# Keys copied ahead of the gate's second half, and a first batch with its own form buffers, later score tiles and paired splats

### What is the reference?

```python
# scan, per batch; decay = exp(-exp(w)) * (0.5 + 0.5 * gate)
num = fwd(ek * v) + bwd(ek * v) - ek * v + euk * v
den = fwd(ek) + bwd(ek) - ek + euk
h = sigmoid(r) * num / den * (0.8 + 0.2 * gate)
# attention, per batch and head
std = softmax(q @ k.T / sqrt(D)) @ v
# splats: affinities of q and k to 8 positions a head
radial = exp(-dist2 * inv2s2); directional = exp(-(dist2 - proj**2) * inv2s2)
aff = (1 - ds) * radial + ds * directional
w = qa @ diag(amplitudes) @ ka.T; w = w / sum(w)
out = (1 - blend) * std @ Wo + blend * (w @ v) @ Wo
x = x + out
x = x + scan2(x, fside) @ binarized(W).T + bias
```

### Which lines change?

`copy_keys` of the next batch goes ahead of the second half of the gate in ScalarE's program. In batch 0 the form of side 1 (keys) gets two quarters of `ratio` of its own, and no longer waits for the affinities of side 0. Score tiles of batch 0's second group begin in step 2 in place of step 1, so that as many tiles lie in one step fewer. The key-value product comes one step later (17 for 16). The splats of batch 0 are mixed two at the end of group 2 and two at the end of group 3, in place of three and one. The decays of batches 2 and 3 are set up in steps 4 and 14 in place of 8 and 16.

```diff
--- before.py
+++ after.py
@@ -107,7 +107,7 @@
 WINDOWS += [[("qk", b + 1, g, 7 + 5 * g, 5) for g in range(G)] + [("v", b + 1, 0, 27, 5)] for b in range(1, B - 1)] + [[]]
 
 
-FORMS_AT, KEYS_AT, KV_AT = (4, 6), 15, 16
+FORMS_AT, KEYS_AT, KV_AT = (4, 6), 15, 17
 
 
 def window_at(b, now):
@@ -123,9 +123,7 @@
 
 
     first, last = 2, STEPS - 2
-    if b == g == 0:
-        first = 1
-    elif g == 0 or (b == B - 1 and g == G - 1):
+    if (g == 0 and b > 0) or (b == B - 1 and g == G - 1):
         return []
     if not first <= step <= last:
         return []
@@ -141,7 +139,7 @@
 
 def splats_at(b, g):
 
-    return ((), (), (0, 1, 2), (3,))[g] if b == 0 else (g,)
+    return ((), (), (0, 1), (2, 3))[g] if b == 0 else (g,)
 
 
 def unit_order():
@@ -330,7 +328,9 @@
         wf_nat = ratio
 
 
-        def forms_of(b):
+        def forms_of(b, side=0):
+            if b == 0 and side:
+                return ratio[:, 0], ratio[:, 1]
             return (ratio[:, 2], ratio[:, 3]) if b == 0 else (squares_2[:, 0], squares_2[:, 1])
 
         def ka_of(b):
@@ -1062,11 +1062,12 @@
                 act.wait_ge(use.full, use.before + 1)
                 if side == 0 and b:
                     act.wait_ge(last.full, last.before + 1)
-                least(act, aff_done, m)
-                nc.scalar.activation(forms_of(b)[1], use.mem[:, 1, :], ACT.Square, bias=npd_col).then_inc(proj_sq, 1)
+                if b:
+                    act.wait_ge(aff_done, m)
+                nc.scalar.activation(forms_of(b, side)[1], use.mem[:, 1, :], ACT.Square, bias=npd_col).then_inc(proj_sq, 1)
 
             def affinities(b, side):
-                dist, perp = forms_of(b)
+                dist, perp = forms_of(b, side)
                 act.wait_ge(perp_done, b * 2 + side + 1)
                 nc.scalar.activation(dist, dist, ACT.Exp, scale=ninv_col)
                 nc.scalar.activation(perp, perp, ACT.Exp, scale=ninv_col).then_inc(aff_exp, 1)
@@ -1152,9 +1153,10 @@
                 slot_passed(ends[3])
                 second_gate(b, 0)
                 slot_passed(ends[4])
+                if ahead:
+                    copy_keys(b + 1)
                 second_gate(b, 1)
                 if ahead:
-                    copy_keys(b + 1)
                     copy_v(b + 1, 1)
                     splat_values(b + 1)
                 slot_passed(ends[5])
@@ -1379,7 +1381,7 @@
 
             def affinities_begun(b, side):
 
-                m, (dist, perp) = b * 2 + side, forms_of(b)
+                m, (dist, perp) = b * 2 + side, forms_of(b, side)
                 use = unit_use("form", b, side)
                 dve.wait_ge(proj_sq, m + 1)
                 nc.vector.tensor_scalar(dist, use.mem[:, 0, :], psq_col, 0.0, ALU.add, ALU.max).then_inc(use.free, 1)
@@ -1503,8 +1505,8 @@
                                 splat_values(0)
                             if now == KV_AT + 1:
                                 divide_queries(0)
-                            if now == STEPS or now == 2 * STEPS:
-                                setup_decays(1 + now // STEPS)
+                            if now in (4, 14):
+                                setup_decays(2 + now // 14)
                         if s == STEPS - 1 and (ahead or g < G - 2):
                             split(b, g + 2)
                     combine(b, g)
```

### What does the profiler show before the change?

How to read it: one execution, slowest core, us unless ns; L and a number is a source line. 1 busy time by engine, 2 the same in 40 slices (tenths; PEclk the granted TensorE clock), 3 DMA queues, 4 the chain that set the end, 5 groups by cost and what they waited for, 6 DMA issues and landing times. The chain is left out here.

```text
span 811.7 us, 8646 instructions
## 1 busy us (share of the span) xinstructions
PE 682.7 (84%) x2970; PEld 297.9 (37%) x2970; DVE 589.4 (73%) x846; ACT 425.6 (52%) x611; POOL 89.5 (11%) x75
## 2 busy tenths in 40 slices
PE   1368879798989987899988988799989987898996
PEld 1234433233333444333333345333333344333244
DVE  3898787977767768877967678876967777655623
ACT  3456445546544553856564553855564552644643
POOL 3143020100000111110000111110000010000000
PEclk9988999889989999999999999999999999899999
DMA  9311240304030500232240410231230410133011
GB/s 259 145 52 46 58 118 13 92 0 105 27 78 27 130 26 15 78 91 55 50 105 27 118 39 14 79 90 33 59 91 14 105 39 1 52 78 79 1 40 52
DMA packets 64475, 52.39 MB, mean 65 GB/s; under 512 B 8240, under 2 KB 49456, under 8 KB 64432
## 3 DMA queue, kind: packets, MB, share of 16 engines
q1 hardware_dynamic: 53728, 47.37, 22.6%
q10 hardware_dynamic: 10704, 4.47, 2.1%
HBM read 22.33 MB, written 4.19 MB: 33 GB/s over the span
## 5 line engine op out<-in xcount | busy, mean ns | idle before, releaser
L1432 DVE TENSOR_REDUCE maxima<-scratch 128x1 f32<-128x512 f32 x256 | 170.3, 684 | 90.9 <-PE scratch L686 87.3
L1114 ACT ACTIVATE probs<-unit 128x1024 f32<-128x1024 f32 x128 | 130.2, 1021 | 146.7 <-PE unit L703 131.2
L686 PE MATMUL scratch<-stack 96*128 96x512 f32 x256 | 131.1, 537 | 32.5 <-DVE maxima L1432 16.3
L719 PE MATMUL mix_v<-probs,v_sb 128*32 128x512 f32 x512 | 140.2, 628 | 9.7 <-ACT probs L1114 8.9
L722 PE MATMUL mix_s<-probs,sum_w 128*32 128x512 f32 x512 | 140.2, 628 | 0.0
L562 POOL TENSOR_TENSOR num<-num,kt_sb 128x512 f32<-128x512 f32 x32 | 49.7, 1553 | 596.4 <-DVE num L1294 596.4
L703 PE MATMUL unit<-stack 97*128 97x512 f32 x256 | 102.9, 486 | 6.9 <-ACT v_sb L1054 2.6
L686 PEld LDWEIGHTS scratch<-stack 96*128 96x128 f32 x256 | 48.8, 192 | 137.0 <-DVE maxima L1432 65.5
L703 PEld LDWEIGHTS unit<-stack 97*128 97x128 f32 x256 | 44.6, 196 | 66.7 <-issue 47.4
L635 PE MATMUL unit<-wv_sb,h_all 128*128 128x512 f32 x128 | 67.2, 624 | 0.0
L623 PE MATMUL unit<-h_all,wq_sb 128*128 128x512 f32 x104 | 58.7, 647 | 4.5 <-DVE ratio L1385 2.4
(11 more groups left out here) (191 smaller groups left out, 1017.2 us busy)
## 6 DMA issues: line engine op xcount, KB each, us to landing
stack<-parts SPq DMA_DIRECT2D x192, 128.0 KB, 2.4
f_in<-in_fside_BxSxS SPq DMA_DIRECT2D x32, 256.0 KB, 2.9
x_in<-in_x SPq DMA_DIRECT2D x16, 256.0 KB, 3.4
x_res<-in_x SPq DMA_DIRECT2D x16, 256.0 KB, 2.7
out<-x ACTq DMA_DIRECT2D x16, 256.0 KB, 2.4
wq_sb<-in_L_attn_Wq SPq DMA_DIRECT2D x1, 1024.0 KB, 6.2
wk_sb<-in_L_attn_Wk SPq DMA_DIRECT2D x1, 1024.0 KB, 8.1
ratio<-in_L_ffn_weight SPq DMA_DIRECT2D x1, 1024.0 KB, 9.2
```

Source lines behind the costliest of these rows:

```text
L686: nc.tensor.matmul(dst[:], head[:, 0, P * t:P * t + P], head[:, 1, :], start=True, stop=True).then_inc(full, 1)
L719: nc.tensor.matmul(mix_v[64 * pr + D * j:64 * pr + D * j + D, :], v_sb[:, t, D * h:D * h + D], probs[:, slot(g, s), j, :], start=(t == 0), ...
L1114: nc.scalar.activation(probs[:, slot(g, s)], use.mem[:], ACT.Exp, scale=SCALE).then_inc(use.free, 1)
L1432: nc.vector.tensor_reduce(maxima[:, g % 2, i:i + 1], use.mem[:], AX.X, ALU.max).then_inc(use.free, 1)
```

### What were the times without the change?

| what | before |
|---|---|
| time, median of 3 runs | 811.87 us (808.74 to 814.02) |
| the profiled execution's own time | 813.4 us |
| its span | 811.7 us |
| mean granted TensorE clock | 0.958 |
| TensorE (PE) busy | 682.7 us, 84% |
| VectorE (DVE) busy | 589.4 us, 73% |
| ScalarE (ACT) busy | 425.6 us, 52% |
| GpSimd (POOL) busy | 89.5 us, 11% |
| TensorE's score tiles, idle before them for the row maxima (line 686) | 16.3 us |

### Did it help?

Change in run time: -2.7%.

| | before | after |
|---|---|---|
| time, median of 4 runs | 810.31 us (808.28 to 814.02) | 787.25 us (787.05 to 793.36) |
| ratio, with 95% interval | | 0.9729 (0.9667 to 0.979) |
| span of the profiled execution | 811.7 us | 785.6 us |
| TensorE busy, same 2970 products | 682.7 us | 669.5 us |
| TensorE idle (span less busy) | 129.0 us | 116.1 us |

The kernel is 2.7% faster, some 23 us by the medians, where 13.5 us were forecast. The last rows hold the answer in short: of the 26.1 us that the profiled span lost, 12.9 us are idle time of TensorE and 13.2 us are its own products, the same ones, taking less time. The second figure is larger than in a usual pair of executions: the profiled one of the kernel before took 813.4 us, more than 48 of the 49 executions that were timed later beside the experiments (medians 808.15 of 26 and 808.3 of 23).

The account below looks back on a forecast made before the run. The kernel was taken as bound by TensorE's own order of work, cut by short waits for ScalarE and VectorE. 811.9 - 9.0 (batch ends) - 4.5 (first batch) = 798.4, say 798.5 us; range 793.5 to 804.5 us.

Parts of the forecast that it names:

- Which way, and which mechanism: Whole kernel: faster by over 1% (chance 0.84), mainly as TensorE's three batch-end stalls for the keys' copy go.
- The sum of the waits: Three batch ends and first batch: TensorE waits removed, 9.0 us and 4.5 us net.
- That the gate half can be moved back at no price: Batch ends, ScalarE: second gate half moves back some 1.2 us, its result wanted some fifteen microseconds later; priced at zero.
- The feared way to the other side: Late third splat and denser tiles bring new 3 us waits per batch in all four; 814 us, slower by over 1%: 0.02.
- the whole 9.0 us goes: Three batch ends: with the keys' copy ahead of the gate, all 9.0 us of TensorE idle in three stalls goes.
- The first batch's 4.5 us: First batch: four TensorE waits, 9.0 us at most, counted as 4.5 us after denser tiles and later splats give part back.
- The price per edit: First batch, at most: sigmoid copy wait 2.6 us, second form 2.4, key-value product 1.7, third splat 2.3; decays a microsecond.

### Why was the prediction wrong in size?

**Which way, and which mechanism: right.** The forecast was 798.5 us (793.5 to 804.5) from 811.9; the kernel took 787.25, below the range. It named the right wait: at three batch ends TensorE stood 3.0 us for a bank of the turned keys, which ScalarE copied only behind the second half of the gate. With the copy in front of it no TensorE instruction waits for it any more.

**The sum of the waits: right.** 9.0 us at the batch ends and 4.5 net in the first batch, 13.5 in all, were forecast; the idle time of TensorE fell by 12.9 us, from 129.0 to 116.1. Of that 8.5 us are in the three batch ends and 4.2 in the first batch.

**That the gate half can be moved back at no price: right.** It is done at 292.7 us in the profile after and wanted at 302.4. The feared way to the other side, new waits of 3 us in every batch, did not come: the steps of the second batch took 117.4 us before and after, those of the third 115.8 and 114.1.

**The step that failed: "the whole 9.0 us goes", taken as all that the batch ends give.** The sum had no term for TensorE's clock, and the clock is the main cause of the larger gain. With the keys' copy moved and nothing else the kernel was faster by a ratio of 0.9837 (0.9795 to 0.9879), 13.2 us (9.8 to 16.6) where the term has 9.0. Behind a 3.0 us stall TensorE often ran at 1.2 GHz for a while: a product of two records took 1.91 us in place of 1.02. Four of the profiled kernels have the stall: the one before, and those with the first batch's edits alone, with paired splats alone, and with form buffers and later tiles alone. In the 6 us behind it their granted clock was below 1.00 in 9 of 12 places, between 0.50 and 0.74. Four have it filled or gone: the one after, that with only the keys' copy moved, and the two with extra products in the stall. There it was 1.00 in 12 of 12. The mean loss of the first four, (1 - clock) x 6 us summed over three ends, is 4.4 us a kernel (3.2, 4.7, 4.7 and 5.0). With the 9.0 of waits that makes 13.4, beside the 13.2 us that moving the copy measured.

What shows the clock to be a cause, and not only to come along with the waits, is the run in which three extra products, 2.7 us together, kept TensorE busy in each stall, with the copy still late: 803.98 us against 808.3, ratio 0.9952 (0.9927 to 0.9977). More work made it faster by 3.9 us.

The same split can be estimated over all executions, and not only the profiled ones, as each has its span and mean granted clock on record: (1 - clock) x span is what the clock cost, and the rest of the span is the time at full clock. It is an estimate, since a slow stretch costs nothing where TensorE idles. Means, in us, as differences from the kernel before (which lost 33.4 to the clock and had 773.1 left in 26 executions, 32.8 and 773.6 in another 23; the four with all edits were timed apart from both and are set against the 26):

| kernel | executions | lost to the clock | rest |
|---|---|---|---|
| all edits | 4 | -7.3 | -12.3 |
| keys' copy moved alone | 4 | -4.3 | -9.6 |
| first batch's edits alone | 7 | -1.8 | -3.1 |
| three extra products in each stall | 12 | -3.0 | -1.0 |
| six extra products in each stall | 12 | -4.1 | +5.7 |
| paired splats alone | 10 | +0.5 | -1.7 |
| form buffers and later tiles alone | 10 | +3.6 | +0.2 |

The rest moves nearly as forecast (12.3 us for 13.5, 9.6 for 9.0); the 7.3 us of clock are what the forecast left out. Of these 4.4 us, by the mean above, stand right behind the three stalls. The 13.2 us by which TensorE's products took less time in the two profiles (682.7 us before, 669.5 after) is more than that, as the profiled execution before was a long one (813.4 us, where the median of 26 is 808.15).

The Trainium skill, "TensorE: Matmul & The Clock Gate", in "What's actually happening", says that the throttled state is the default and that activity releases it; the trace agrees, with 0.50 to 0.74 behind 9 of the 12 idle places and 1.00 behind all the filled ones. The same section has the window of the clock's activity monitor run free of the kernel's own start; that fits three equal stalls in one execution followed by 0.72, 0.50 and 1.00.

**The first batch's 4.5 us: about right as a sum, wrong in its parts.** With the first batch's edits alone the ratio was 0.994 (0.9898 to 0.9983), 4.8 us (1.4 to 8.2). VectorE, which the forecast called near full there, was busy 117.7 of 158.0 us, about 75%. The price per edit does not hold. Own form buffers and later score tiles alone removed 3.4 us of two waits and got 2.6 back as others, and the kernel was slower, 1.0052 (1.0021 to 1.0083). Paired splats alone gave 0.999 (0.9962 to 1.0017), no measurable change. In the profiled executions the idle time of TensorE in the first batch was 20.3 us before, 18.7 and 19.3 with these parts, 14.5 with all of the first batch's edits and the keys' copy left late, and 16.1 in the kernel with all edits. The later key-value step and the moved decays were not run by themselves.

**What stays open.** The two halves, run apart, multiply to 0.9778; the whole measured 0.9729 (0.9667 to 0.979), which covers it. Against the 26 later executions of the kernel before (808.15) the whole is at 0.974, and in the split above the halves add up to 12.7 us of rest and 6.1 of clock for 12.3 and 7.3, so little is left between them. Only 4.2 of the 13.2 us of lower product time in the two profiles lie in the batch ends. Some lies where the change touches nothing, as in the last batch's steps (75.0 us before, 70.9 after): where the slow stretches away from the stalls fall, and why, no run shows.

### What carries over to other kernels?

Price a stall of TensorE as its length plus what the clock does behind it: look at the granted clock, and at the time of one product, in the few microseconds after the stall, and over several such places, since the same stall is punished in one and not in the next. A profile is one execution: take the mean clock of many before a difference in busy time is given to an edit. When a wait can't be taken away, work that fits inside it can pay by itself (3.9 us here); work that overruns it costs about its overrun (5.7 us for 6.9, ahead of what the clock gave back). An edit that shortens a wait in a stretch where three engines hand work to each other should be tried alone before it is given a price: there, 3.4 us of waits came back as 2.6 us of others.

### What did the runs show of the hardware?

A stall of 3.0 us, in a stretch where TensorE was otherwise nearly always busy, was enough to bring 1.2 GHz behind it in 9 of 12 places; this was not expected of so short a gap. The price came in steps: the second batch end, with the same work and the same wait, took 66.2 us in one profile, 68.1 in another and 69.9 in a third, with 1.00, 0.72 and 0.50 behind the stall and 1.00, 0.97 and 0.93 over the whole end.

The clock also goes with the scatter between executions of one kernel. Among the 23 of the kernel before, the three that were granted 0.966 had spans of 800.1 to 803.2 us, the three at 0.954 had 808.7 to 811.1. Whether filling the stalls narrows that scatter is not shown: with three extra products 12 executions lay between 803.21 and 805.68 us, but with six, where the clock behind the stalls was 1.00 too, 12 lay between 805.28 and 815.49.
